# Where a conv, sort and gate chain does its depthwise convolutions, and how its step-size products are formed

**Trace summary.** How to read it: one execution, slowest core, us unless ns; L and a number is a source line. 1 busy time by engine, 2 the same in 40 slices (tenths; PEclk the granted TensorE clock), 3 DMA queues, 4 the chain that set the end, 5 groups by cost and what they waited for, 6 DMA issues and landing times. The chain is left out here.

```text
span 2217.5 us, 74196 instructions; the slowest of 8 cores (2188.3 to 2217.5 us)
## 1 busy us (share of the span) xinstructions
PE 1891.4 (85%) x33504; PEld 1402.8 (63%) x33504; DVE 1760.7 (79%) x1712; ACT 1584.1 (71%) x2167; POOL 696.2 (31%) x222
## 2 busy tenths in 40 slices
PE   6789898654999899988999692989999999969998
PEld 4589744334777777777777471445555555549998
DVE  7887287895999999889999475888888888856765
ACT  5965456755999989787866145999999999952222
POOL 0000000003999999888989313000000000000000
PEclk8899998557999999999999795999999999989999
DMA  3000133336453535455553403100001111012220
GB/s 115 1 16 29 47 143 119 112 107 151 122 131 103 131 96 128 116 128 138 140 136 95 158 27 128 60 26 28 28 28 29 30 30 29 21 48 82 78 103 23
DMA packets 112492, 180.60 MB, mean 81 GB/s; under 512 B 16712, under 2 KB 76120, under 8 KB 109808
## 3 DMA queue, kind: packets, MB, share of 16 engines
q1 hardware_dynamic: 112176, 175.86, 27.4%
HBM read 121.98 MB, written 52.96 MB: 79 GB/s over the span
## 5 line engine op out<-in xcount | busy, mean ns | idle before, releaser
L1366 POOL TENSOR_TENSOR s_hc<-s_h,s_crep 128x1536 f32<-128x1536 f32 x192 | 662.2, 3486 | 46.3 <-DVE s_h L1398 45.6
L2013 ACT ACTIVATE s_probs<-s_ps 128x1536 f32<-128x1536 f32 (+1 forms) x448 | 576.3, 1494 | 22.9 <-PE s_ps L2130 22.3
L1398 DVE TENSOR_TENSOR_SCAN s_h<-s_decay,s_carry,s_ps 128x768 f32<-128x768 f32 x256 | 440.5, 1791 | 20.5 <-PE s_ps L1227 19.4
L1227 PE MATMUL s_ps<-s_diag,s_duT 128*32 128x128 f32 x13824 | 410.5, 275 | 51.0 <-issue 31.5
L1227 PEld LDWEIGHTS s_ps<-s_diag,s_duT 128*32 128x32 f32 x13824 | 391.9, 111 | 84.6 <-issue 77.1
L1338 ACT ACTIVATE s_decay<-s_delta,s_rates 128x768 f32<-128x768 f32 x384 | 357.1, 931 | 89.5 <-DVE s_h L1398 76.4
L2168 PE MATMUL s_ps<-s_probs,vaug 128*6 128x288 f32 (+8 forms) x7168 | 360.9, 323 | 4.7 <-DVE s_y L2084 4.7
L2122 PE MATMUL s_ps<-s_q,s_k 21*128 21x288 bf16 (+8 forms) x3584 | 196.1, 241 | 47.5 <-ACT s_probs L2013 37.7
L1398 DVE TENSOR_TENSOR_SCAN s_h<-s_decay,s_ps 128x768 f32<-128x768 f32 x128 | 214.6, 1735 | 20.9 <-PE s_ps L1227 17.7
L2168 PEld LDWEIGHTS s_ps<-s_probs,vaug 128*6 128x6 f32 (+1 forms) x7168 | 149.3, 87 | 119.8 <-issue 5.5
L2070 DVE SCALAR_TENSOR_TENSOR s_apart<-s_apart,s_power 128x1408 f32<-128x1408 f32 x128 | 207.3, 1620 | 2.2
(11 more groups left out here) (248 smaller groups left out, 2927.1 us busy)
## 6 DMA issues: line engine op xcount, KB each, us to landing
s_delta<-delta SPq DMA_DIRECT2D x92, 384.0 KB, 4.7
expert_raw<-in_W_dram SPq DMA_DIRECT2D x16, 1024.0 KB, 7.4
s_k<-kparts SPq DMA_DIRECT2D x128, 81.0 KB
u<-s_u SPq DMA_DIRECT2D x8, 1152.0 KB, 4.3
delta<-s_big SPq DMA_DIRECT2D x8, 1152.0 KB, 4.2
duT<-xpad SPq DMA_DIRECT2D x16, 576.0 KB, 3.7
s_duT<-duT SPq DMA_DIRECT2D x24, 384.0 KB, 4.6
s_crep<-bc SPq DMA_DIRECT2D x96, 96.0 KB, 2.9
```

Source lines behind the costliest of these rows:

```text
L1227: last = nc.tensor.matmul(drive(n)[STRIP * s:STRIP * (s + 1), k * P:(k + 1) * P], duT[:, q % 3, k, STRIP * g:STRIP * (g + 1)], diag[:, dia ...
L1366: pool.tensor_tensor(hc[:, slots, :], h[:, slots, :], crep[:, m:m + 1, :].broadcast_to([P, PAIR, SPAN]), ALU.mult).then_inc(weighted, 1)
L1398: dve.tensor_tensor_scan(h[:, n % RING, :], decay[:, n % DECAYS, :], drive(n), before, ALU.mult, ALU.add).then_inc(scanned, 1)
L2013: act.activation(probs[:, n % PROBS, 0:size, :], ps[:, at:at + size, :], ACT.Exp, scale=HEAD_DIM ** -0.5).then_inc(probs_done, 1)
```

**Old kernel.**

| | before |
|---|---|
| median of 3 runs | 2212.36 us (2211.61 to 2213.29) |
| profiled execution | 2219.32 us, slowest core's span 2217.5 us |
| busy, share of the span | PE 85%, DVE 79%, ACT 71%, POOL 31% |
| 250 to 300 us | PE 38.96, DVE 30.04, ACT 24.27 us busy, granted clock 0.90 |
| 300 to 400 us | PE 88.0, DVE 75.3, ACT 68.0 us busy, granted clock 0.83 |
| 400 to 500 us | PE 55.7, DVE 91.6, ACT 60.3 us busy, granted clock 0.52 |

**Task.**

```python
# L0: layernorm, conv branch -> importance scores, soft sort of the tokens, then
xz2 = jnp.einsum('bld,ed->bel', x_sorted, m_in_proj_w)
yf = mamba_branch(xz2, ...); yb = mamba_branch(jnp.flip(xz2, -1), ...)

def mamba_branch(xz, conv_w, conv_b, xproj_w, dtproj_w, dtproj_b, A_log, D):
    x, z = jnp.split(xz, 2, axis=1)                   # x: 512 channels x 2304 tokens
    x = silu(dwconv(x, conv_w, conv_b, (D_CONV - 1, 0)))   # 4 taps for each channel
    xd = jnp.einsum('bdl,kd->bkl', x, xproj_w)        # 16 rows dt, 16 B, 16 C
    dt, Bm, Cm = xd[:, :16], xd[:, 16:32], xd[:, 32:]
    delta = jax.nn.softplus(jnp.einsum('brl,dr->bdl', dt, dtproj_w) + dtproj_b[None, :, None])
    A = -jnp.exp(A_log)
    return selective_scan(x, delta, A, Bm, Cm, D) * silu(z)
# then out projection, attention (L1_attn) and a mixture of experts (L1_ffn)
```

**Patch.**

- The forward convolutions of tiles 1, 2 and 3 are done in the sort stage, into `u_first`, in three parts: tokens 0 to 1535 after the last permutation tile is built, then 384 tokens behind each of the last two sort tiles. Their silu stays in the gates stage. `u_first` also holds four tensors that the sort needs only early.
- Of the other five convolutions, (0, 0), (1, 2), (1, 3) and (1, 1) are on VectorE, and (1, 0) on TensorE.
- Convolution weights, biases, identity and `w_xp` are loaded in the sort stage; `w_dt` is loaded in the gates stage three times and split into high and low parts on GpSimd.
- `w_xp` gets its dt columns three times, so that `xd` has 80 rows. VectorE rounds these to `fp32r` and leaves the remainder in one group of rows, and the step-size product is one `fp32r` product of depth 80 in place of an `fp32` product of depth 16. This is done once for each direction.
- The polynomial and the max of a round take two operations in place of three. Direction 1's `xd` is formed in rounds 1 to 3.

```diff
+CONVS_FIRST = (1, 2, 3)
+def sort_stage(nc, x, w, xtok_dram, xpad, sz_dram, u_first, consts):
...
-        srow = sb("srow", [P, TOKENS])
...
+        spare = u_first[:, :, :].rearrange("p e n -> p (e n)")
+        srow = spare[:, 0:TOKENS]
+        w_min = spare[:, TOKENS:TOKENS + 4 * INNER].rearrange("p (a e) -> p a e", a=CT)
+        w_in = spare[:, TOKENS + 4 * INNER:TOKENS + 5 * INNER].rearrange("p (a e) -> p a e", a=CT)
...
+        BEHIND_HATS = 4
+        NEXT = 7
+        def first_columns(part):
+            if part:
+                return slice((BEHIND_HATS + part - 1) * SORT_COLS, (BEHIND_HATS + part) * SORT_COLS)
+            return slice(0, BEHIND_HATS * SORT_COLS)
+        def tap_input(t, k, out_cols):
+            return xpad[:, t, out_cols.start + k:out_cols.stop + k]
...
+            xp = w["m_xproj_wT"].rearrange("(a p) e -> p a e", p=P)
+            for dst, src in [(next_convw[:, :, :], w["m_conv_w"].rearrange("(a p) o k -> p a (o k)", p=P)),
+                             (next_cols[:, 0, :], w["m_conv_bcol"]), (next_cols[:, 1, :], w["m_dtproj_bcol"]),
+                             *((next_w_xp[:, :, RANK * at:RANK * (at + n)], xp[:, :, RANK * first:RANK * (first + n)])
+                               for at, n, first in ((0, 2, 0), (2, 1, 0), (3, 1, 2), (4, 1, 0)))]:
+                sp.dma_start(dst, src).then_inc(next_in, 16)
...
+            def first_taps(part):
+                for i, e in enumerate(CONVS_FIRST):
+                    out_cols = first_columns(part)
+                    act.wait_ge(proj_used, (out_cols.stop // SORT_COLS - 1) * ROWS_OUT + e + 1)
+                    act.activation(u_first[:, i, out_cols], tap_input(e, 0, out_cols), ACT.Identity,
+                                   bias=next_cols[:, 0, e:e + 1], scale=next_convw[:, e, 0:1]).then_inc(first_tapped, 1)
             def take_rows(t):
                 if t >= 2:
                     act.wait_ge(out_done[t % 2], 16 * (t // 2))
                 for e in range(ROWS_OUT):
                     n = t * ROWS_OUT + e
+                    if e == DT and t >= BEHIND_HATS:
+                        first_taps(t - BEHIND_HATS + 1)
...
+            act.wait_ge(next_in, 16 * NEXT)
+            act.wait_ge(pad_zero, 2)
+            first_taps(0)
             take_sorted(SORT_TILES - 1)
             take_rows(SORT_TILES - 2)
             take_rows(SORT_TILES - 1)
...
+            def convolve_first(part, i):
+                out_cols = first_columns(part)
+                dve.wait_ge(first_tapped, len(CONVS_FIRST) * part + i + 1)
+                for k in range(1, TAPS):
+                    step(dve.scalar_tensor_tensor(u_first[:, i, out_cols], tap_input(CONVS_FIRST[i], k, out_cols),
+                                                  next_convw[:, CONVS_FIRST[i], k:k + 1], u_first[:, i, out_cols],
+                                                  ALU.mult, ALU.add))
+            dve.wait_ge(next_in, 16 * NEXT)
+            convolve_first(0, 0)
+            convolve_first(0, 1)
             split_sorted(SORT_TILES - 1)
+            convolve_first(0, 2)
+            for part in (1, 2):
+                for i in range(len(CONVS_FIRST)):
+                    convolve_first(part, i)
...
+        HIGH_ROWS, B_ROWS, LOW_ROWS, C_ROWS, AGAIN_ROWS = (slice(RANK * n, RANK * (n + 1)) for n in range(5))
+        ROWS_DT = 5 * RANK
+        PE_CONVS = [(1, 0)]
+        PE_TILES = 1
+        DVE_CONVS = [(0, 0), (1, 2), (1, 3), (1, 1)]
+        U_ORDER = [(0, t) for t in CONVS_FIRST] + DVE_CONVS
+        XD_ORDER = [t for d, t in U_ORDER[:DT]]
...
+        SPLIT_BEHIND = 3
         TURNS = 6
         TURN_BLOCKS = TT // TURNS
-        XD_AT = {2: (0, 1, 2), 3: (3, 4)}
+        XD_AT = {1: (0, 1), 2: (2, 3), 3: (4,)}
...
-            for dst, src, done in ((convw[:, :, :], w["m_conv_w"].rearrange("(a p) o k -> p a (o k)", p=P), conv_in),
-                                   (cols[:, 0, :], w["m_conv_bcol"], conv_in), (ident[:, :], w["ident"], conv_in),
-                                   (cols[:, 1, :], w["m_dtproj_bcol"], weights_in),
-                                   (w_xp[:, :, :], w["m_xproj_wT"].rearrange("(a p) e -> p a e", p=P), weights_in),
-                                   (w_dt[:, :], w["m_dtproj_wT"], weights_in)):
-                sp.dma_start(dst, src).then_inc(done, 16)
+            sp.wait_ge(raw_zero, 1)
+            for rows in (HIGH_ROWS, LOW_ROWS, AGAIN_ROWS):
+                sp.dma_start(w_raw[rows, :], w["m_dtproj_wT"]).then_inc(raw_in, 16)
...
-                        last = nc.tensor.matmul(banks("dt", 2 * i + hf)[:, c, :], w_dt[:, t * P:(t + 1) * P],
-                                                xd[0:RANK, d, at:at + THIRD], start=True, stop=True)
+                        last = nc.tensor.matmul(banks("dt", 2 * i + hf)[:, c, :], w_dt[:, t * P:(t + 1) * P].bitcast(FP32R),
+                                                xs[:, at:at + THIRD].bitcast(FP32R), start=True, stop=True)
...
-            pe.wait_ge(conv_in, 16 * 3)
-            pe.wait_ge(pad_zero, 2)
-            pe.wait_ge(taps_built, 1)
-            convolve(0)
-            pe.wait_ge(weights_in, 16 * 3)
-            pe.wait_ge(silu_done, 2)
             for j, a in enumerate(XD_ORDER):
                 u_ready(pe, 0, a)
                 for c, (c0, cn) in enumerate(CHUNKS):
-                    last = nc.tensor.matmul(ps[0:ROWS_XD, 2 + c, 0:cn], w_xp[:, a, :], u[:, 0, a, c0:c0 + cn],
+                    last = nc.tensor.matmul(ps[0:ROWS_DT, 2 + c, 0:cn], w_xp[:, a, :], u(0, a)[:, c0:c0 + cn],
                                             start=(j == 0), stop=(j == DT - 1))
                     if j == DT - 1:
                         last.then_inc(xd_mm, 1)
             pe.wait_ge(xd_done, NC)
-            pe.wait_ge(taps_built, PE_TILES)
+            pe.wait_ge(built, PE_TILES + 3)
...
-                    if i == DT:
-                        pe.wait_ge(xd_done, DIRECTIONS * NC)
+                    if i % DT == 0:
+                        pe.wait_ge(xs_done, 2 * (i // DT + 1))
                     steps(i)
...
+            first_tap(0, 0)
+            for t in CONVS_FIRST:
+                silu(0, t)
+            for d, t in DVE_CONVS[1:]:
                 first_tap(d, t)
-            silu(0, 1)
-            silu_product(0)
-            silu(0, 2)
-            silu(0, 3)
+            silu(0, 0)
...
                         silu(1, 3)
+                        silu(1, 1)
...
+            pool.memset(w_raw, 0.0).then_inc(raw_zero, 1)
             for t in range(PE_TILES):
                 pool.tensor_tensor(dtap[:, t, :, :], ident[:, :].rearrange("p (o l) -> p o l", o=1).broadcast_to([P, TAPS, P]),
                                    convw[:, t, :].rearrange("p (k o) -> p k o", o=1).broadcast_to([P, TAPS, P]),
-                                   ALU.mult).then_inc(taps_built, 1)
+                                   ALU.mult).then_inc(built, 1)
+            pool.wait_ge(raw_in, 16 * 3)
+            pool.tensor_scalar(w_dt[:, :].bitcast(FP32R), w_raw, 1.0, None, ALU.mult).then_inc(built, 1)
+            pool.wait_ge(built, PE_TILES + 1)
+            pool.tensor_tensor(w_dt[AGAIN_ROWS, :].bitcast(FP32R), w_raw[AGAIN_ROWS, :], w_dt[AGAIN_ROWS, :],
+                               ALU.subtract).then_inc(built, 2)
...
+            def split_rows(d):
+                if d:
+                    dve.wait_ge(dt_mm, 2 * DT)
+                dve.wait_ge(xd_done, (d + 1) * NC)
+                dve.tensor_scalar(xs[:, :].bitcast(FP32R), xd[:, d, :], 1.0, None, ALU.mult).then_inc(xs_done, 1)
+                dve.wait_ge(xs_done, 2 * d + 1)
+                dve.tensor_tensor(xs[LOW_ROWS, :].bitcast(FP32R), xd[LOW_ROWS, d, :], xs[LOW_ROWS, :],
+                                  ALU.subtract).then_inc(xs_done, 1)
             for n, (d, t) in enumerate(DVE_CONVS):
+                if n == SPLIT_BEHIND:
+                    split_rows(0)
                 dve.wait_ge(tap_done, n + 1)
                 for k in range(1, TAPS):
-                    ins = dve.scalar_tensor_tensor(u[:, d, t, :], tap_rows(d, t, k), convw[:, t, k:k + 1], u[:, d, t, :],
+                    ins = dve.scalar_tensor_tensor(u(d, t), tap_rows(d, t, k), convw[:, t, k:k + 1], u(d, t),
...
                 step(dve.tensor_tensor(li, li, other[:, :], ALU.add))
-                step(dve.tensor_scalar(other[:, :], ei, -0.5, 1.0, ALU.mult, ALU.add))
-                step(dve.tensor_tensor(other[:, :], other[:, :], ei, ALU.mult))
-                step(dve.tensor_tensor(li, li, other[:, :], ALU.max))
+                if i == DT - 1:
+                    split_rows(1)
+                step(dve.scalar_tensor_tensor(other[:, :], ei, -2.0, ei, ALU.add, ALU.mult))
+                step(dve.scalar_tensor_tensor(li, other[:, :], -0.5, li, ALU.mult, ALU.max))
```

More of the change, by code:

```diff
@@ L89, in sort_stage @@
         xn_low = sb("xn_low", [P, TT, DIM])
-        ident = sb("ident", [P, P])
+        ident, next_w_xp, next_convw, next_cols = consts
```

(108 more changed lines are left out.)

4 lines of the change are left out of this document (removed).

**Estimate beforehand.** VectorE was taken to set the pace around the change; 10.8 us (earlier first exponential) + 10.3 (shorter rounds) + 18.6 (waits) - 3.9 (splitting) = 35.8 us saved, giving 2177 us, range 2167 to 2193 us.

**Effect.** New time over old: 0.9839, so faster.

| | before | after |
|---|---|---|
| median | 2212.47 us (4 runs, 2211.61 to 2213.29) | 2178.14 us (4 runs, 2172.13 to 2179.35) |
| ratio to before | | 0.9839, 95% interval 0.9821 to 0.9858 |
| profiled execution | 2219.32 us, slowest span 2217.5 us (core 7) | 2179.35 us, slowest span 2177.6 us (core 2) |
| same core 7, span | 2217.5 us | 2163.1 us |
| core 7, last operation of the eight rounds ends | 507.1 us | 468.5 us |

The account below looks back on a forecast made before the run.

Parts of the forecast that it names:

- the sum: Up to the end of the eight rounds: 10.8 + 10.3 + 18.6 - 3.9 = 35.8 us saved, all on the path.
- VectorE's gap of 11.2 us in the sort: Before the sort's last split: takes 10.5 of the moved products' 23.6 us; TensorE's 17 us cover nearly all the rest.
- The first exponential: Start of the gates stage: with nine tap products moved into the sort, it comes near 305 us, 10.8 us earlier.
- Shorter rounds: Eight rounds on VectorE: a 1.36 and two 2.56 us operations become two of about 2.62, saving 10.3 us in all.
- Waits for the exponential: In the rounds, VectorE's 23.9 us of waiting for later exponentials falls to about 5 us: 18.6 us saved.
- about 5 us left behind the remaining convolution: Round 1: VectorE still waits about 5 us behind the one convolution that stays on TensorE.
- the fp32r step sizes' share of the waits: TensorE in the rounds: single-pass step-size products take 1 us a round, 2 at half clock, instead of 6.8 or 8.
- 3.9: In the rounds on VectorE: splitting direction 1's rows adds 3.9 us.
- The feared case: TensorE at half clock, convolution 18 us longer, none of 23.6 us hidden in the sort's tail: about 2218 us; slower 0.03.

**Why the prediction was right, and where its steps missed.**

- **The outcome.** 2177 us was forecast for 2178.1 measured, 35.8 us of gain for 34.3. That it came within 1.1 us is in part luck. Up to the rounds' end core 7 gained 38.7 us, 3 more than the sum. And the kernel before was measured by four executions of 2211.6 to 2213.3 us; eleven others had a median of 2220.7, which would make the gain 42.5. By the mean span of the eight cores it is 39.4 (2204.3 to 2164.9).
- **The main cause.** The largest part is VectorE's tap products moved under the sort's tail. VectorE was the pacing engine at the start of the gates stage and stood idle at the sort's end, where TensorE still had 17 us of products. With the three forward convolutions back in the gates stage the kernel took 2200.6 us against 2178.1, and the gates stage, from its first tap operation to the end of its eight rounds, 227.4 us against 203.0. The prediction's reading was that VectorE's gap of 11.2 us in the sort and TensorE's 17 us take nearly all of 23.6 us. The conclusion held: the sort's last products began at 242.52 us against 242.06 on the same core, and the stage started no later than without the moved work. The price was undersized: in pieces of 1536 and 384 tokens the products took 28.4 us and not 23.6, and the last of them ended 3.0 us behind TensorE's last product. That cost nothing, since VectorE had 11.20 and 19.40 us idle there before.
- **The first exponential, predicted 10.8 us earlier.** It came at 305.20 us, from 315.96: 10.8. The term is a net one: with fp32 step-size products and nothing to split it comes 5.6 us earlier still (34.9 us after the stage's start and not 40.5). One count in it is misstated: three products were said to be added on VectorE for one tile that TensorE had, and six were, for two tiles. The sum went by the right total, 15 - 9 + 6 = 12.
- **Shorter rounds, predicted 1.3 us each, 10.3 in all.** This term was undersized. Without waits and split a round took 20.90 us before ((191.17 - 23.94)/8) and 19.45 after ((163.27 - 3.77 - 3.94)/8): 11.7 us in all. Rounds without any wait took 20.82 and 19.42 us, 1.4 less each. The estimate took 2.62 us for the new operation with two tensors and a constant, from the tap products; it took 2.56, as the plain two-tensor operations do. Putting the third operation back cost the stage 10.4 us.
- **Waits for the exponential, predicted 18.6 us saved.** 20.2 were (23.94 to 3.77 us on one core), undersized by 1.6. Both causes that it named, fp32 step-size products and convolutions on TensorE, were real: the waits came back to 16.0 to 23.7 us with fp32 step-size products, and to 13.1 to 15.1 us with the second convolution back on TensorE, where direction 1's rows were put back with it and have a share that was not measured. The forecast of about 5 us left behind the remaining convolution became 2.5 to 3.9.
- **Where the sum misleads: its terms are not savings by themselves.** It adds the rounds' 10.3 us and the fp32r step sizes' share of the waits without saying that neither comes without the other. Durations of the gates stage with two or three operations for a round's polynomial and max, and in brackets the mean span of the eight cores, convolutions placed as after the change:

| | two operations | three operations |
|---|---|---|
| fp32r step sizes, with splits | 203.0 us (2164.9) | 213.4 us (2173.7) |
| fp32 step sizes | 210.9 us (2167.3) | 211.1 us (2168.1) |

  With fp32 step sizes the shorter round of VectorE is worth 0.2 us of the stage, since the loop of ScalarE and TensorE sets many of the late rounds at 21.9 us. With three operations the fp32r product costs 2.3 us net: what comes with its splits (5.6 us ahead of the first exponential, 4.0 in round 3) is more than the 7.0 us of waits it removes. Only together do they save 8.1 us of the stage. In the mean spans the order is the same and the sizes are smaller, 3.2 us for both together; the difference arose behind the rounds, and its cause is open. The sum came out since the change has both.
- **Why fp32 hurts there.** A round's step-size products took 8.04 us in fp32 and 2.29 in fp32r at a granted clock of 0.50, the lower of the two levels (1.2 GHz), which TensorE had in rounds in which it was partly idle (31.4 us busy of the 50 from 400 to 450 us with fp32, core 1). The Trainium skill, "FP8 and Floating Point Precision", section "TensorE Precision Notes", has true FP32 as four passes through the array; the ratio here, 3.5, is near that.
- **Whole kernel against stage.** Core 7 gained 38.7 us up to the rounds' end (10.8 + 20.2 + 11.7 - 3.9 gives 38.8), the mean span of the cores 39.4, the medians of the slowest core 34.3. The last is the odd one out, and the low draw of the kernel before (2212.5 us against 2220.7) could account for more than the difference. Something else showed in the profiled execution: four cores were granted 0.80 of full clock in part of the sort and came about 8 us later to its end. Means as low as theirs (0.912 to 0.918) stand beside cores of the kernel before too, in executions of 2213.3 to 2225.3 us, so nothing ties them to the change; but their sort was not traced there. The Trainium skill, "TensorE: Matmul & The Clock Gate", section "Seeing it yourself", has a peak-current limiter that takes a whole die to 13/16 of the clock, 0.81; the 0.80 to 0.81 on all four cores of one die agrees with that level, but in the profiles with fp32 step-size products alone and with three operations alone only cores 6 and 7 had it and cores 4 and 5 of the same die 1.00, and with the second convolution back on TensorE cores 0, 1, 6 and 7, where the page has the whole die: there the measurement decides.
- **The feared case, about 2218 us**, of a convolution at half clock and nothing hidden did not come: the remaining convolution took 18.5 us at a granted clock of 0.85 (before, one took 17.2 to 17.9 us at 0.88 to 0.91), and all of the moved work was hidden.

**What to carry to other kernels.**

Work of the engine that paces a stage is best moved into the idle time that the same engine has under another engine's tail in the stage before; check that its inputs are there in parts, as the sort's tiles were. Two engines that take turns in a loop form a max and not a sum: shortening one of them pays only down to the other, so price such changes together, and check the pair with each put back. When a faster format needs splitting on the pacing engine, count what the splits cost: here 9.6 us (7.9 of them the splits themselves) against 7.0 us of waits removed, as long as VectorE's own round was the longer one; with that round shortened the same product removed 17.1 us of waits.

**What the runs showed of the hardware.**

- VectorE's tap operations, which read two tensors, were slower while GpSimd worked. The first three of the gates stage took 9.04 us while GpSimd split the step-size weights (3.05 us and 2.50 us on small tiles), and 7.92 us without those two:

```profile
267.06 9.04 DVE L1006 SCALAR_TENSOR_TENSOR s_u_last<-xpad,front_convw,s_u_last 128x2304 f32<-128x2304 f32 x3 [4.68 <-ACT s_u_last L886]
...
267.98 3.05 POOL L983 TENSOR_SCALAR s_w_dt<-s_e 80x512 fp32r<-80x512 f32 x1 [1.68 <-DMA s_e<-in_m_dtproj_wT_dram]
...
271.18 2.50 POOL L985 TENSOR_TENSOR s_w_dt<-s_e,s_w_dt 16x512 fp32r<-16x512 f32 x1 [0.15 <-POOL s_w_dt L983]
```
```profile
266.68 7.92 DVE L985 SCALAR_TENSOR_TENSOR s_u_last<-xpad,front_convw,s_u_last 128x2304 f32<-128x2304 f32 x3 [4.70 <-ACT s_u_last L883]
```

  The first fence is the changed kernel, core 7, the second the one with fp32 step sizes, core 0. With the three forward convolutions back in the gates stage the same shows inside one kernel: nine products beside the split took 24.72 us, the nine behind them 23.60. The Trainium skill, "SBUF — State Buffer", section "Who interferes with whom", says that a VectorE instruction with two SBUF inputs contends with a GpSimd instruction that reads SBUF; these 1.1 us agree.
- With TensorE's granted clock identical rounds differed between cores. With the kernel before, core 4 was granted 0.59 and core 7 0.50 from 440 to 480 us. On core 4 the fp32 products of the last four rounds took 4.69, 8.04, 5.57 and 4.69 us and the rounds 20.8 to 21.0; on core 7 they took 8.04 in every one, and the rounds 21.9 or 24.0. After the change, with 1.3 to 2.3 us of products, all eight cores have 19.4 us in every round from round 1 on, but for the 23.4 us of the one with the split.
